# An audio block with expert choice: v at 128 columns, three row buffers, and unread products on TensorE

**Profiler page.** The page is one execution under the profiler, slowest core; times in us unless marked ns, Lnnn a source line. Parts: engine busy times, 40 slices in busy tenths (PEclk is TensorE's granted clock), DMA queues, the critical chain, the costliest instruction groups (busy, mean ns, idle before and its releaser), DMA issues. The chain is left out here.

```text
span 634.0 us, 15489 instructions
## 1 busy us (share of the span) xinstructions
PE 488.3 (77%) x6262; PEld 350.0 (55%) x6262; DVE 406.6 (64%) x797; ACT 288.4 (45%) x545; POOL 355.2 (56%) x267
## 2 busy tenths in 40 slices
PE   4799989999899999999724543258779797797880
PEld 3457656776477777777514442235555565556650
DVE  5444895768766677777647777875766767765110
ACT  1455643556435666666204442036444563445640
POOL 7047743577335865555400000176787878888874
PEclk9889997999889999999955555559797897987996
DMA  6210132132222323321241000012442534424232
GB/s 242 56 33 4 44 83 66 37 84 58 67 77 56 84 51 79 79 78 54 56 122 38 0 0 1 7 35 57 64 78 50 70 63 62 76 48 72 49 30 25
DMA packets 45139, 37.01 MB, mean 58 GB/s; under 512 B 5842, under 2 KB 39186, under 8 KB 44948
## 3 DMA queue, kind: packets, MB, share of 16 engines
q1 hardware_dynamic: 33176, 25.85, 15.1%
q0 software_dynamic: 11264, 8.72, 10.2%
q10 hardware_dynamic: 636, 1.54, 0.7%
HBM read 12.89 MB, written 16.96 MB: 47 GB/s over the span
## 5 line engine op out<-in xcount | busy, mean ns | idle before, releaser
L752 POOL TENSOR_TENSOR prob<-prob,cst 125x1000 f32<-125x1000 f32 x48 | 102.6, 2138 | 87.6 <-ACT prob L639 87.6
L1393 POOL DMA_INDIRECT out<-y,idx_add x64 | 101.8, 1590 | 18.3 <-issue 16.9
L639 ACT COPY prob<-ps_score 125x1000 f32<-125x1000 f32 x48 | 47.6, 992 | 90.5 <-PE ps_score L418 90.4
L1371 POOL DMA_INDIRECT taken<-rows_dram,idx x64 | 69.8, 1091 | 19.3 <-issue 18.7
L1543 DVE TENSOR_TENSOR slot_hot<-numbers,bank 125x4096 bf16<-125x4096 bf16 x18 | 79.4, 4412 | 0.0
L1250 PE MATMUL bank<-takenT,w_sb 128*128 128x512 f32 x128 | 71.7, 700 | 1.7 <-ACT hidden L1325 1.1
L1259 PEld LDWEIGHTS bank<-w_sb,hidden 128*128 128x128 f32 x512 | 58.4, 192 | 24.1 <-ACT hidden L1325 24.1
L1259 PE MATMUL bank<-w_sb,hidden 128*128 128x128 f32 x512 | 61.3, 278 | 11.7 <-ACT hidden L1325 11.7
L1325 ACT ACTIVATE hidden<-bank,b_sb 128x512 f32<-128x512 f32 x64 | 43.6, 687 | 51.7 <-PE bank L1250 51.6
L886 DVE TENSOR_TENSOR prob<-ps_score,cst 125x1000 f32<-125x1000 f32 x48 | 57.4, 1196 | 9.1 <-PE ps_score L418 9.0
L1360 POOL TENSOR_TENSOR carrier<-cst 1x1 f32<-1x1 f32 x25 | 10.1, 403 | 94.6 <-DVE idx L1556 88.7
(11 more groups left out here) (184 smaller groups left out, 919.7 us busy)
## 6 DMA issues: line engine op xcount, KB each, us to landing
rows_dram<-row_sb SPq DMA_DIRECT2D x16, 404.3 KB
out<-row_sb SPq DMA_DIRECT2D x16, 375.0 KB
w_sb<-in_L_ffn_W SPq DMA_DIRECT2D x16, 256.0 KB
r_in<-smooth SPq DMA_DIRECT2D x32, 93.8 KB, 3.7
e_in<-s_norm SPq DMA_DIRECT2D x32, 93.8 KB, 2.1
cst<-in_consts SPq DMA_DIRECT2D x1, 1703.0 KB
xin<-in_x ACTq DMA_DIRECT2D x4, 375.0 KB, 7.3
taken<-rows_dram,idx POOLq DMA_INDIRECT x64, 2.6
```

Of the source, the lines that this page charges most:

```text
L639: act.copy(prob[no % 2][:, 2:4, :, :].rearrange("p g c i -> p g (c i)"), ps_score[0:C, 2:4, 0:4 * C]).then_inc(high_copied, 1)
L752: pool.tensor_tensor(scores, scores, const("mask", C)[:, H // 2 * C:].rearrange("p (g i) -> p g i", g=2) .unsqueeze(2).broadcast_to([C, 2, ...
L1371: pool.indirect_dma_start(out=taken[it.slot][:, g, :], out_offset=None, in_=rows_dram[:, :], in_offset=bass.IndirectOffsetOnAxis(ap=idx[it ...
L1393: pool.indirect_dma_start(out=out_rows[:, :], out_offset=bass.IndirectOffsetOnAxis(ap=idx_add[it.slot][:, g:g + 1], axis=0), in_=y[it.slot ...
```

**Old kernel.**

| | before |
|---|---|
| median of 3 runs | 631.08 us (630.94 to 636.57) |
| the profiled execution | 635.75 us, its span 634.0 us |
| mean granted clock of PE | 0.851 of full speed |
| PE busy | 488.3 us (77%) |
| PE's weight loads | 350.0 us (55%) |
| DVE busy | 406.6 us (64%) |
| ACT busy | 288.4 us (45%) |
| POOL busy | 355.2 us (56%) |
| DMA | 37.01 MB, mean 58 GB/s |

**Computes.**

```python
# embedding: difference in time, linear map to 128, two-way exponential smoothing, linear map
x_emb = einsum('btc,dc->btd', x_diff, W_ve) + b_ve
x_smooth = (ewma(x_emb) + flip(ewma(flip(x_emb)))) * 0.5
h = einsum('btd,ed->bte', x_smooth, W_lin) + b_lin
# attention with decay, 8 heads of 16, on layernorm(h)
scores = einsum('bihd,bjhd->bhij', q, k) / 4 * decay      # decay = gamma_h ** (i - j) for j <= i, else 0
h = h + silu(z @ wg.T + bg) * einsum('bhij,bjhd->bihd', scores, v)
# experts choose tokens, on x_flat = layernorm(h) as [12000, 128]
probs = softmax(x_flat @ Wr, axis=0)                       # over the tokens
vals, idx = top_k(probs.T, 1024)                           # 8 experts, 1024 tokens each
out_e = gelu(x_flat[idx] @ W1 + b1) @ W2 + b2              # 128 -> 512 -> 128
h = h + zeros.at[idx].add(vals * out_e)
```

**Change tried.** The diff does seven things.

1. `value_units` and `w_v` go. v is made as t is, by `token_units`, in six products of 128 columns into two banks v0 and v1; a plain step has 16 units in place of 18. ACT copies each bank in one instruction into the two places of `v_split`, in runs of 16 (a `v_split` chunk is 288 columns wide now), bank v1 first. The zeros are set once, by two memsets on DVE at the start.
2. `values(it, p)` waits for v1 with p = 0 and for v0 with p = 1 and 2, and `state_unit` through the order of ACT's copies.
3. `row_sb` has three buffers.
4. On DVE, in steps 2 and 6, `smooth_sum` goes from the end of the step to the next step, behind `states` and `low_scores(own, 1)`; the statistics of the rows (`norm_stats`) go with it.
5. Seven products of 512 columns, whose result nothing reads, stand at the end of stage one on PE.
6. `keep_warm(n, to, width)` issues n such products on PE. It is called ahead of the search (2 and 1 of 512 columns), in each round of it (5 of 128 columns behind L1190, 2 behind L1197), behind it (6, then 3 wide), and between the units up to the first expert's first layer (5, twice 1, 4 and 8 wide).
7. POOL no longer builds `w_v`.

```diff
-VALUE_CHUNKS = ((4, 5), (2, 3), (1,), (0,))
+ROW_BUFS = 3
+SPLIT = 2 * D + 2 * DH
...
-            order += [(u, n + 1) for u in ("t0", "t1", "v0", "v1", "v2", "v3")]
+            order += [(u, n + 1) for u in ("t0", "t1", "v0", "v1")]
...
-        row_sb = [sb(f"row_sb{k}", [C, NC, ROW]) for k in range(2)]
+        row_sb = [sb(f"row_sb{k}", [C, NC, ROW]) for k in range(ROW_BUFS)]
...
                 j = VARIANCE_AT.get(it)
                 o = claim(f"a{p}", it)
-                pe.wait_ge(read[f"v{p}"], it + 1)
-                if p == 2:
-                    pe.wait_ge(read["v3"], it + 1)
+                pe.wait_ge(read["v0" if p else "v1"], it + 1)
+                if no == 0:
+                    pe.wait_ge(zeros_set, 2)
                 if p == 0:
...
                               start=True, stop=True).then_inc(filled[f"g{k}"], 1)
 
-            def token_units(it):
-                ps = [claim(f"t{k}", it) for k in range(2)]
+            def token_units(it, name, w):
+                ps = [claim(f"{name}{k}", it) for k in range(2)]
                 for c in range(HALF):
                     for k, at in enumerate((0, 64)):
                         m = pe.matmul(ps[k][0:C, c * D:(c + 1) * D],
                                       e_in[it % PER_BLOCK][at:at + CH + 2, chunk(k * HALF + c)],
-                                      w_raw[at:at + CH + 2, 1, :], start=True, stop=True)
+                                      w_raw[at:at + CH + 2, w, :], start=True, stop=True)
                         if c == HALF - 1:
-                            m.then_inc(filled[f"t{k}"], 1)
-
-            def value_units(it, ks):
-                ps = [claim(f"v{k}", it) for k in ks]
-                if it == 0 and ks[0] == 0:
-                    pe.wait_ge(values_weights, 2)
-                last = len(VALUE_CHUNKS[ks[0]]) - 1
-                for i in range(last + 1):
-                    for k, o in zip(ks, ps):
-                        at = 64 * (k % 2)
-                        m = pe.matmul(o[0:C, i * 2 * D:(i + 1) * 2 * D],
-                                      e_in[it % PER_BLOCK][at:at + CH + 2, chunk(VALUE_CHUNKS[k][i])],
-                                      w_v[at:at + CH + 2, :, :].rearrange("p w d -> p (w d)"), start=True, stop=True)
-                        if i == last:
-                            m.then_inc(filled[f"v{k}"], 1)
+                            m.then_inc(filled[f"{name}{k}"], 1)
...
             def state_unit(it):
                 pe.wait_ge(read["t1"], it + 1)
-                pe.wait_ge(read["v2"], it + 1)
...
                 if after is not None:
-                    token_units(after)
+                    token_units(after, "t", 1)
                     scores(after, 0)
-                    value_units(after, (0, 1))
-                    value_units(after, (2, 3))
+                    token_units(after, "v", 2)
                 if own is not None:
                     values(own, 2)
 
             all_steps(step)
+            pe.wait_ge(high_copied, B * PAIRS)
+            for k in range(7):
+                pe.matmul(ps_score[:, 3, :], const("centre"), const("projections"), start=True, stop=True)
...
             def rows(it, k):
-                if k == 0 and it >= 2:
-                    act.wait_ge(logits_kept, it - 1)
-                    act.wait_ge(h2_out[it % 2], it // 2 * 16)
-                    act.wait_ge(rows_out[it % 2], it // 2 * 16)
+                if k == 0 and it >= ROW_BUFS:
+                    act.wait_ge(logits_kept, it - ROW_BUFS + 1)
+                    act.wait_ge(h2_out[it % ROW_BUFS], it // ROW_BUFS * 16)
+                    act.wait_ge(rows_out[it % ROW_BUFS], it // ROW_BUFS * 16)
                 act.wait_ge(filled[f"o{k}"], it + 1)
...
             def values_out(it, k):
-                if k == 0 and it >= 2:
+                if k == 1 and it >= 2:
                     act.wait_ge(valued, (it - 1) * PAIRS)
                 act.wait_ge(filled[f"v{k}"], it + 1)
-                first, n = VALUE_CHUNKS[k][0], len(VALUE_CHUNKS[k])
-                act.copy(v_split[it % 2][:, first:first + n, :].rearrange("p c d -> p (c d)"),
-                         bank_of(f"v{k}", it)[0:C, 0:n * 2 * D]).then_inc(read[f"v{k}"], 1)
+                own_half = v_split[it % 2][:, k * HALF:(k + 1) * HALF, :].rearrange("p c (e y) -> p c e y", e=2)
+                act.copy(own_half[:, :, :, 0:D].rearrange("p c e (g z) -> p c e g z", z=2 * DH)[:, :, :, :, 0:DH],
+                         bank_of(f"v{k}", it)[0:C, 0:HALF * D].rearrange("p (c g e d) -> p c e g d", c=HALF, e=2, d=DH)
+                         ).then_inc(read[f"v{k}"], 1)
...
                     high_scores(after, 0)
-                    for k in range(4):
+                    for k in (1, 0):
                         values_out(after, k)
...
+            for k in range(2):
+                dve.memset(v_split[k][:, :, :], 0.0).then_inc(zeros_set, 1)
 
             def smooth_diff(j):
...
                 if own is not None:
                     states(own)
                     low_scores(own, 1)
+                if n - 1 in SMOOTH_AT:
+                    smooth_sum(SMOOTH_AT[n - 1])
+                    norm_stats(last, 0)
+                    norm_stats(last, 1)
                 if last is not None:
                     norm_moments(last)
...
                     low_scores(after, 0)
                 if j:
                     smooth_backward(j)
-                if before is not None:
+                if before is not None and not j:
                     norm_stats(before, 0)
                     norm_stats(before, 1)
                 if own is not None:
                     gated_out(own, 2)
-                if j:
-                    smooth_sum(j)
                 if n in POWER_AT:
                     spread_rstd(POWER_AT[n])
...
 
+            def keep_warm(n, to, width=512):
+                for k in range(n):
+                    pe.matmul(to[:, 0:width], const("centre"), const("projections")[:, 0:width], start=True, stop=True)
+
...
 
+            keep_warm(2, banks[7])
             pe.wait_ge(dve_step, 2)
...
                       start=True, stop=True).then_inc(ends_spread, 1)
+            keep_warm(1, banks[7])
             with pe.Fori(0, ROUNDS // UNROLL) as i:
                 for j in range(UNROLL):
...
+                    keep_warm(5, banks[7], 128)
                     pe.wait_ge(counted_act, r + 1)
                     pe.matmul(banks[5][:, 1:3], const("same_expert"), sign_sums[:, :], start=False, stop=False,
                               skip_group_check=True)
                     pe.wait_ge(counted_dve, r + 1)
                     pe.matmul(banks[5][:, 0:2], const("same_twice"), counts[:, :], start=False, stop=True,
                               skip_group_check=True).then_inc(totals_done, 1)
-
+                    keep_warm(2, banks[7], 128)
+
+            keep_warm(6, banks[7])
             pe.wait_ge(rows_ranked, 1)
             pe.matmul(banks[4][:, 0:1], const("earlier_row"), sure_rank[:, T - 1:T], start=True, stop=True)
             pe.matmul(banks[4][:, 1:2], const("earlier_row"), band_rank[:, T - 1:T], start=True, stop=False,
...
                       skip_group_check=True).then_inc(offsets_done, 1)
+            keep_warm(3, banks[3])
...
                     m.then_inc(place_turned, 1)
 
+            keep_warm(5, banks[3])
...
                 pe.wait_ge(idx_done, it.no)
                 for t in range(TILES):
...
                     if t % (TILES // HOT_PARTS) == 0:
+                        if early(it, 1) and t:
+                            keep_warm(1, banks[3])
 
                         pe.wait_ge(hot_done, it.no * HOT_PARTS + t // (TILES // HOT_PARTS) + 1)
                     m = pe.matmul(ps_idx[:, 0:2 * G], slot_hot[it.slot][:, t // RUN, :, t % RUN],
...
             index(item(0))
 
+            keep_warm(4, banks[3])
             pe.wait_ge(exp_sums_done, 1)
             pe.matmul(banks[4][:, 0:E], const("ones"), exp_sums[:, :], start=True, stop=True).then_inc(sums_spread, 1)
+            keep_warm(8, banks[3])
             pe.wait_ge(inverse_done, 1)
 
```

More of the change, by code:

```diff
@@ L212, in program @@
         w_raw = s1("w_raw", [98, 4, D])
-        w_v = s1("w_v", [98, 2, D])
         xin = s1("xin", [128, BLOCKS, T])
@@ L238, in program @@
         k_tok = s1("k_tok", [C, NC, D])
-        v_split = [s1(f"v_split{k}", [C, NC, 2 * D]) for k in range(2)]
+        v_split = [s1(f"v_split{k}", [C, NC, SPLIT]) for k in range(2)]
         gate = [s1(f"gate{k}", [D, T]) for k in range(2)]
@@ L353, in step @@
                 if last is not None:
-                    slot = last % 2
+                    slot = last % ROW_BUFS
                     sp.wait_ge(row_done, last + 1)
@@ L952, in finish_rows @@
             def finish_rows(it):
-                row = row_sb[it % 2]
+                row = row_sb[it % ROW_BUFS]
                 dve.wait_ge(rstd2_done, it + 1)
```

42 lines of the change are left out of this document (16 added, 26 removed).

**Predicted.** PE was taken to bound the first stage, with a half-rate clock in the search. Savings of 14.0 + 14.3 + 0.5 - 2.6 + 6.8 + 2.2 = 35.2 us led to 598 us, range 586 to 611.

**Effect.** Change in run time: -3.6%.

The changed kernel takes 611.59 us (median of 607.17, 611.59 and 611.60; a fourth execution, not in the median, took 609.59), the kernel before 631.08: a ratio of 0.964, 95% interval 0.956 to 0.972. That is faster, and 13.6 us slower than the 598 forecast, 0.6 us above the upper end of the range. On another chip the changed kernel had 610.15 us (6 runs, 605.50 to 612.54), and the kernel before had medians of 632.63 to 633.61 on three (11 runs each), so the change is worth 20 to 23 us, where 35.2 had been summed up.

What follows compares the result with a forecast made beforehand.

Steps and rivals of the forecast that it cites:

- The narrower v: First stage, PE: six v products of 128 columns and no wait for ACT save 0.93 us per item, 14.0 us.
- Item 0: First stage: no saving counted from the narrower v, since its state unit stands directly behind the eviction.
- The moved sum: DVE, steps 2 and 6: moving the sum to the next step saves 7.15 us each, 14.3 us for both.
- The second wait goes: Behind steps 2 and 6: PE's wait of 1.96 us for the states disappears once the sum is moved.
- the first wait: Behind steps 2 and 6: PE's 0.69 us wait for `gated_out(own, 2)`, of which 0.5 us was taken to remain.
- rival 2: The clock falls at steps 3 and 7 all the same, 10 us less gained, 608 us; chance 0.12.
- The unread products: Stage two, PE: cost 2.6 us at the start, save 6.8 in the search and 2.2 behind it.
- rival 3: Search: the products cost what they save, narrow ones late or rounds falling back; 7 us less, 605 us; chance 0.10.
- Rival 5: Search: the full rate is never granted; 14 us slower, 645 us; chance 0.05.
- The third buffer: End of stage one: earlier copies mostly queue longer on DMA; 0.5 us saved, bounds 0 and 3.8.
- the products at the start: First rounds of the search: unread products cost 2.6 us until the clock rises, with bounds 0 and 6.

Runs made afterwards that it cites:

- the quiet kernel: Changed kernel with POOL's four powers in one instruction, plus backward scan and sum moved behind the states in steps 3 and 7, row statistics back: 596.55 us.

**Why the prediction was right in its sign and too good by 13.6 us.**

**The narrower v** was right in its size: 0.93 us an item forecast, 0.95 to 1.01 found, and 14.1 us by the medians where POOL does not stand in the way. Item 0, counted at nothing, gave 0.6: from the start of its v products to its state unit PE took 2.62 us (36.18 to 38.80) and now takes 2.02 (35.77 to 37.79). The copies take 0.49 us each, as taken.

**The step that was missing** is POOL in steps 5 and 9. The text asked what is late next on ACT, and took all other steps for plain. These two have four powers, 5.3 us, on POOL besides its masks, 14.5 us of work in a row, and once a step lasts 14.70 us POOL's last mask reaches 1.0 us further into the next step. The price was 2.5 and 3.0 us against the forecast for steps 6 and 10, and it goes when POOL has 1.2 or 1.65 us less to do (5.1 and 6.0 us measured). None of the rivals named it.

**The moved sum** was mis-sized, 14.3 us forecast. "The second wait goes" was wrong: the price of contention was weighed for the sum at its new place (0.94 taken, 0.93 found), not for the states' scan, which came to lie beside the mask at 2.06 us. Of 2.65 us of waits 1.82 stayed, where 0.5 had been taken: the first wait came out as taken (0.53), and the 1.29 us are the second. So rival 2 came true in part: the clock fell in step 3 in every profile with these waits, and in step 7 in some. By the medians the move is worth 2.4 us; moving the scan as well is worth some 8 (605.04 to 596.55, on two chips).

**The unread products**: -2.6, 6.8 and 2.2, together 6.4 us, were forecast; the profiles give -0.59, 6.22 and 2.02, together 7.65, and the quiet kernel 6.6 to 6.9. The product on ACT's counts starts 1.56 us after the count (333.71 against 332.15), as without them: five narrow ones just fit, and rival 3 did not come. Rival 5 did not come either: the clock is up by the first count.

```profile
332.15 0.92 ACT L1283 ACTIVATE scratch_act<-lg_rows,thresholds 128x750 f32<-128x750 f32 x1 [1.41 <-DVE thresholds L1432]
...
333.71 0.38 PE L1184 MATMUL bank<-sign_sums,cst 128*128 128x2 f32 x2
...
334.35 0.16 DVE L1460 TENSOR_SCALAR_CACHE_REDUCE passed<-bank 128x3 f32<-128x3 f32 x1 [0.22 <-PE bank L1187]
...
335.07 0.92 ACT L1283 ACTIVATE scratch_act<-lg_rows,thresholds 128x750 f32<-128x750 f32 x1 [1.41 <-DVE thresholds L1432]
```

A round is 2.92 us against the 3.32 of the earlier trace rows, 0.40 less where 0.45 was counted.

**The third buffer** was taken at 0.5 and is worth nothing, for the reason given: stage two still starts right behind SP's last issue.

```profile
299.07 4.32 SPq L355 DMA_DIRECT2D rows_dram<-row_sb  x1
...
303.93 1.49 PE L1161 MATMUL bank<-cst,logits 125*128 125x125 f32 x6 [6.65 <-PEq L997]
```

Steps 6 and 10 (about 5.5 us) and the stall left in 3 and 7 (some 8) account for the miss: without them the kernel takes 596.55 us, where the forecast had said 598. That the two numbers lie so close is luck in part: v gave some 1.5 us more than its 14.0, the products at the start cost 2 us less than was taken, and the kernel before differs by up to 2.5 us between the chips (631.08 to 633.61).

**What stays open**: what makes a fall of the clock last 3.4, 6.9 or 10.3 us, or not happen, behind the same waits. Six profiles have the waits of 0.53 and 1.29 us in steps 3 and 7 (the changed kernel twice, and with the gate's product moved, the powers in one, no unread products, two buffers). Worked out from the granted clock as above, the clock fell in step 3 in all six, for some 3.5 or 7 us; in step 7 it held in three and fell in the others for some 3.5, 7 and 10 us. So the 10.2 us of the kernel before and the 6.8 with the sum back or with the narrower v alone, seen in one profile each, do not tell these kernels apart, and no run tells the cause.

**What to carry to other kernels.**

When the bounding engine's period shrinks, count the work of every other engine in every kind of step, the odd ones above all: an engine that had 14.5 us of work in a row, in two of sixteen steps of 15.7 us, took back 5.6 of the 16 us won once they were to last 14.7. When an instruction moves, ask what else shifts against the other engine's schedule, not only what the moved one costs at its new place. Products that nothing reads paid here because they sat inside the gaps of the very loop whose clock was low; those around the loop alone brought nothing.

**What the runs showed of the hardware that was not expected.**

Small DVE instructions on SBUF that began beside a POOL mask ended just behind it, whatever they take alone. 125x6 on the moments took 1.64 us with 1.61 of a mask left, and 0.17 alone; the states' scan took 2.06 with 1.71 left, and 0.49 alone. The copy to `rstd_wide` took 2.45, 1.46 and 1.24 us with 2.04, 1.05 and 0.82 us of a mask left beside it, and 0.56 with none:

```profile
19.10 0.56 DVE L848 COPY rstd_wide<-rstd_tok 125x768 f32<-125x768 f32 x1
```

The states' products, which read PSUM and one SBUF tile, took 0.31 us beside the mask of step 10 as before. It goes the other way too: in step 3 of the quiet kernel POOL's 125x6 power, begun 0.17 us behind the backward scan and then beside the sum, took 2.72 us in place of 1.33.

A power on POOL costs mostly by its columns: 1.33 us for 6 and 4.16 for 24. And PE's clock fell behind two waits of 0.53 and 1.29 us within 3 us in some steps, stayed up behind the same two in others, and behind waits of 0.24 and 0.51 us fell as well, though not in step 6 of the narrower v alone (0.23 and 0.51 us, clock 1.00).
